# Eight key spreads per batch moved from VectorE to GpSimd in a fused attention kernel

## What was changed

The four spreads of the keys' high part and the four of the low part become `tensor_scalar` operations of GpSimd, issued four places later in its program, after its copies for `vb3` and ahead of its work on `csum` and `em`. The spreads of the queries stay on VectorE. The start places of the maxima are written out as lists that hold the same places as the formulas did (6 to 28, and 42 to 68). `affine` gets a wait on its own last operation.

```diff
-AT_PROJECT, AT_QUERIES, AT_KEYS = (1, 5), (1, 6), (1, 8)
+AT_PROJECT, AT_QUERIES, AT_KEYS = (1, 5), (1, 6), (1, 12)
...
 # GpSimd
+                def spread_keys(part):
+
+                    if part == 0:
+                        pool.wait_ge(S.hi_cast, 4)
+                        if prev is None:
+                            after(pool, "ln_h1")
+                        if cur is not None:
+                            pool.wait_ge(S.k_in[2], 48)
+                            pool.wait_ge(S.k_in[3], 48)
+                    else:
+                        pool.wait_ge(S.lo_cast, 4)
+                    src = k_hl[:, part, :].rearrange("p (g j) -> p g j", g=G)
+                    for i in range(4):
+                        ins = pool.tensor_scalar((k4hi, k4lo)[part][:, :, i, :], src, head_of_row[:, i:i + 1], None, ALU.mult)
+                    done_sem = (S.k4hi_done, S.k4lo_done)[part]
+                    ins.then_inc(done_sem, 1)
+                    pool.wait_ge(done_sem, 1)
...
                     pool.tensor_tensor(hb, hb, rows_sb[:, 3:4, :].to_broadcast([P, TB, D]), ALU.add).then_inc(S.h_ready, 1)
+                    pool.wait_ge(S.h_ready, 1)
...
                     if nxt is not None:
+                        if i - at(AT_KEYS) in (0, 1):
+                            spread_keys(i - at(AT_KEYS))
...
 # VectorE
-                def spread_keys(part):
-
-                    if part == 0:
-                        dve.wait_ge(S.hi_cast, 4)
-                        spread(lambda i: k4hi[:, :, i, :], k_hl[:, 0, :].rearrange("p (g j) -> p g j", g=G), S.k4hi_done)
-                    else:
-                        dve.wait_ge(S.lo_cast, 4)
-                        spread(lambda i: k4lo[:, :, i, :], k_hl[:, 1, :].rearrange("p (g j) -> p g j", g=G), S.k4lo_done)
...
-                        if i - at(AT_KEYS) in (0, 1):
-                            spread_keys(i - at(AT_KEYS))
```

More of the change, by code:

```diff
@@ L139 @@
 AT_ADD_DEN, AT_ADD_NUM = (3, 14), (3, 14)
-START_1, STEPS_1 = (0, 6), 23
-START_0, STEPS_0 = (2, 2), 28
+FIRST_1 = (6, 7, 8, 9, 10, 11, 12, 13, 14, 15, 16, 17, 18, 19, 20, 21, 22, 23, 24, 25, 26, 27, 28)
+FIRST_0 = (42, 43, 44, 45, 46, 48, 49, 50, 51, 52, 54, 55, 56, 57, 59, 60, 61, 62, 63, 65, 66, 67, 68)
 FILL = (0, 0, 0, 0, 0, 0, 0, 0, 0, 0, 0, 2, 0, 0, 0, 0, 0, 0, 0, 0, 0, 0, 0, 0, 0, 0, 0, 0, 0, 0, 0, 0, 0, 0, 0, 0, 0, 0, 0, 0, 0, 0, 0, 0, 3, 0, 1, 0, 0, 0, 0, 0, 0, 0, 0, 0, 0, 0, 0, 0, 0, 0, 0, 0, 0, 0, 0, 0, 0, 0, 0, 0, 0, 0, 0, 0, 0, 0, 0, 0)
@@ L161, in maxima @@
         for c in range(MAX_CHUNKS):
-            places[1, c] = at(START_1) + STEPS_1 * c // MAX_CHUNKS
+            places[1, c] = FIRST_1[c]
     if nxt:
         for c in range(MAX_CHUNKS):
-            places[0, c] = at(START_0) + STEPS_0 * c // MAX_CHUNKS
+            places[0, c] = FIRST_0[c]
     return places
```

## The program it belongs to

```python
smask = (np.bitwise_and(i[:, None], i[None, :]) == 0)
h = x + _pos_encoding(Sx, Dx)
def layer(h, p):
    q = (h @ wq + bq_).reshape(Bx, Sx, H, HD).transpose(0, 2, 1, 3)
    k = (h @ wk + bk_).reshape(Bx, Sx, H, HD).transpose(0, 2, 1, 3)
    v = (h @ wv + bv_).reshape(Bx, Sx, H, HD).transpose(0, 2, 1, 3)
    scores = jnp.einsum('bhqd,bhkd->bhqk', q, k) * scale
    scores = scores * smask
    a = jax.nn.softmax(scores, axis=-1)
    att = jnp.einsum('bhqk,bhkd->bhqd', a, v)
    att = att.transpose(0, 2, 1, 3).reshape(Bx, Sx, Dx) @ wo + bo_
    h = _ln(h + att, g1, be1)
    ff = jax.nn.gelu(h @ w1 + b1_, approximate=False) @ w2 + b2_
    h = _ln(h + ff, g2, be2)
    return (h, None)
```

## The kernel as it stood

| | before |
|---|---|
| median of 3 executions | 1632.13 us (1628.17 to 1632.24) |
| profiled execution, its own time | 1628.99 us |
| span of its trace | 1627.2 us |
| TensorE (PE) busy | 1245.8 us, 77% |
| VectorE (DVE) busy | 1273.5 us, 78% |
| ScalarE (ACT) busy | 959.8 us, 59% |
| GpSimd (POOL) busy | 438.8 us, 27% |
| chain of waits that ended last | PE 45%, DVE 30%, ACT 9%, issue 9%, DMA 5% |

### Its profile

One profiled execution on the slowest core, in us unless ns is written; L12 is line 12 of the kernel. 1 busy time (PEld: TensorE's weight loads), 2 busy tenths in 40 slices (PEclk: granted clock), 3 DMA queues, 4 the chain that ended last, 5 costly groups with the idle time before them and its releaser, 6 DMA issues.

```text
span 1627.2 us, 30836 instructions
## 1 busy us (share of the span) xinstructions
PE 1245.8 (77%) x10950; PEld 894.7 (55%) x10950; DVE 1273.5 (78%) x2498; ACT 959.8 (59%) x1739; POOL 438.8 (27%) x638
## 2 busy tenths in 40 slices
PE   3588787788777787687787787878868878877774
PEld 2246565555555565555555556556646556565454
DVE  6789769869769868868968958967976986986875
ACT  5366566566557557556656646656646656664641
POOL 6311421421322312312412412222132142132324
PEclk8689899899899799989989979979979998988886
DMA  3333303304303203212121230230430330320000
GB/s 71 94 68 91 67 2 69 68 1 91 69 1 69 60 9 80 47 33 49 27 63 42 51 68 12 59 68 1 90 69 1 70 68 1 91 63 1 2 30 26
DMA packets 62339, 78.93 MB, mean 49 GB/s; under 512 B 10248, under 2 KB 49176, under 8 KB 57308
## 3 DMA queue, kind: packets, MB, share of 16 engines
q1 hardware_dynamic: 62176, 76.79, 21.2%
HBM read 11.36 MB, written 2.10 MB: 8 GB/s over the span
## 4 chain that ended last, share of the span: by engine, by line
PE 45%; DVE 30%; ACT 9%; issue 9%; DMA 5%; SPq 1%; POOL 0%; DVEq 0%; ACTq 0%; POOLq 0%
DVE plo L1512 9%; PE sums L766 6%; PE s L873 6%; DVE mx L1493 6%; PE s L730 5%; PE s L749 5%; PE work L883 5%; DMA km<-xn 4%; ACT probs L1025 3%; PE sums L760 3%; DVE stats L1357 2%; PE work L817 2%; PE work L845 2%; DVE hid L1466 2%; PE work L640 2%
## 5 line engine op out<-in xcount | busy, mean ns | idle before, releaser
L1025 ACT ACTIVATE probs<-s 128x512 f32<-128x512 f32 (+1 forms) x768 | 436.2, 575 | 385.2 <-PE s L749 368.3
L1512 DVE TENSOR_TENSOR plo<-probs 128x512 bf16<-128x512 f32 (+1 forms) x768 | 543.7, 725 | 115.3 <-ACT probs L1025 96.9
L1493 DVE TENSOR_REDUCE mx<-s 128x1 f32<-128x512 f32 (+3 forms) x600 | 346.5, 593 | 137.4 <-PE s L730 132.2
L749 PE MATMUL s<-qs,ks 128*128 128x128 f16 (+4 forms) x1584 | 304.9, 279 | 67.9 <-ACT probs L1025 35.0
L730 PE MATMUL s<-km,xq 68*128 68x128 f16 (+5 forms) x1584 | 230.2, 253 | 94.6 <-DVE mx L1493 71.3
L766 PE MATMUL sums<-probs,vbw 128*128 128x128 bf16 (+4 forms) x2208 | 263.5, 233 | 11.4 <-ACT probs L1025 7.1
L766 PE MATMUL sums<-plo,vbw 128*128 128x128 bf16 (+4 forms) x2208 | 254.7, 230 | 0.0
L730 PEld LDWEIGHTS s<-km,xq 68*128 68x128 f16 x1584 | 122.6, 117 | 200.8 <-DVE mx L1493 117.9
L749 PEld LDWEIGHTS s<-qs,ks 128*128 128x128 f16 x1584 | 129.2, 101 | 125.6 <-ACT probs L1025 61.5
L766 PEld LDWEIGHTS sums<-probs,vbw 128*128 128x128 bf16 x2208 | 159.1, 100 | 59.4 <-issue 21.6
L1194 POOL TENSOR_SCALAR rstd<-mv 128x4 f32<-128x4 f32 (+1 forms) x58 | 15.6, 269 | 572.0 <-DVE mv L1360 571.7
(11 more groups left out here) (146 smaller groups left out, 1872.6 us busy)
## 6 DMA issues: line engine op xcount, KB each, us to landing
ks<-hid SPq DMA_DIRECT2D x96, 256.0 KB, 4.2
xq<-hid SPq DMA_DIRECT2D x48, 256.0 KB, 3.9
ks<-k4lo SPq DMA_DIRECT2D x48, 256.0 KB, 3.8
qs<-q_hl SPq DMA_DIRECT2D x144, 64.0 KB, 2.9
km<-xn SPq DMA_DIRECT2D x24, 128.0 KB, 4.9
w_sb<-in_w SPq DMA_DIRECT2D x12, 256.0 KB, 3.7
rows_sb<-in_rows SPq DMA_DIRECT2D x6, 256.0 KB, 3.7
h<-in_x SPq DMA_DIRECT2D x2, 512.0 KB, 4.4
```

What stands on the lines that cost most here:

```text
L749: mm = pe.matmul(dst if f == 0 else packed(dst, f, 5), ks[:, u, f, :, :].rearrange("p i j -> p (i j)"), rhs, start=True, stop=True)
L1025: act.activation(probs[:, ph.buffer(n), 0:used], s2[:, c % 2, 0:used], ACT.Exp, scale=SCALE).then_inc(S.p_ready, 1)
L1493: ins = dve.tensor_reduce(mx[:, s, g:g + k], s1[:, c % 2, at:at + k * n].rearrange("p (k n) -> p k n", n=n), AX_X, ALU.max)
L1512: dve.tensor_tensor(plo[:, ph.buffer(n), 0:used], w, high, ALU.subtract).then_inc(S.lo_ready, 1)
```

## Forecast, written ahead of the run

VectorE was taken to bound the kernel around the key spreads. Holds of 6.6 us less 3.35 us and 0.94 us lose 2.3 us per phase, 25 us over 11; with the long-operation risk, 1660 us, range 1618 to 1705.

## Timing with the edit

The edit cost 2.2% of the run time.

| | before | after |
|---|---|---|
| median | 1630.97 us (1628.17 to 1632.24, four runs) | 1672.15 us (1654.64 to 1681.11, four runs) |
| ratio to before, with its 95% interval | | 1.0219 (1.0139 to 1.0299) |
| profiled execution, its own time | 1628.99 us | 1673.79 us |
| span of its trace | 1627.2 us | 1672.0 us |
| PE busy | 1245.8 us | 1274.8 us |

The kernel became slower. The median takes in all four runs; the ratio leaves out the one of 1681.11 us, which lies over 1.5% above the fastest and counts as a slow one. VectorE lost 96 spreads and is still busy for longer. GpSimd grew by 290 us.

The account below looks back on a forecast made before the run.

Parts of the forecast that it names:

- The prediction's sum: Per phase with attention: holds of VectorE less removed work and idle time, 2.3 us lost, 25 us over 11 phases.
- 6.6 us of holds: VectorE's subtractions beside the moved key spreads: six held 1.1 us each per phase by GpSimd's operations.
- 3.35 us of work spared: Key spreads taken from VectorE: 1.68 + 1.67 us per phase, only part of which could show.
- 0.94 us of idle time: VectorE's existing idle time before the first maxima pass, subtracted from the holds in each phase.
- Its other branch, for long operations: If GpSimd's spread operations took near 2.4 us each: up to 8 us lost per phase, 90 us.
- The price of a spread on GpSimd: One-input operation over 1024 columns, scaled from a copy: estimated 1.3 us each, 10 us for eight.
- the gain at 1 us: Part of VectorE's removed work that shows before the first maxima: about 1 us in each of 11 phases.
- a hold of 2.28 us by one of the products: Evidence for holds: one VectorE subtraction beside GpSimd's product took 2.28 us, against 0.57 each in a row.

## Afterwards

### Why the prediction held, and where its mechanism did not

The forecast was 1660 us, between 1618 and 1705, slower with a chance of 0.7; the kernel took 1672.15 us. Time and direction were right. The main cause was another one than the prediction named, and that the time came so near was in part luck. The prediction's sum was 6.6 us of holds less 3.35 us of work spared and 0.94 us of idle time. The holds by spreads ahead of the products measured about 3.4 us in one phase: by the same sum, no loss at all. Its other branch, for long operations, put up to 90 us of loss, some 1720 us; the spreads were longer than it assumed there (2.84 us against 2.4). The loss of 41 to 48 us came in the main from a term that neither branch has.

- **The main cause.** The eight spreads take 24.4 us on GpSimd, and its two products over 1024 columns stand behind them in its queue. In one phase they began 5.4 us after their input was ready. There they held two neighbouring subtractions of VectorE for 5.13 us instead of 1.3; TensorE idled 4.59 us, and its granted clock fell from 1.00 to 0.50. Before, the products held two subtractions as well, for 4.29 us in all, but one at a time, and the clock stayed at 1.00. Up to the last maxima a phase took 55.6 us before and 58.2 to 58.6 with the pair held; in the one phase after the change whose products missed the pair, with all its spreads on GpSimd, it took 55.9. With the products alone made late, and every spread left on VectorE, the kernel took 1653.60 us, 26 us over the 1628.00 of before. With all spreads on GpSimd and the products let past that pair, it took 1647.27 us against 1675.59 on the same chip. Either way the meeting of products and pair is worth more than half of the loss of 41 to 48 us.

- **The clock is part of it.** With TensorE fed 20 filler matmuls during its wait, the pair was held as long as ever (5.14 us), the clock stayed at 1.00, and the kernel took 1653.00 us. In phases with the held pair the end of the maxima came about 1.1 us earlier, some 7 us over six such phases (an estimate); in three other phases of that run the products missed the pair, and part of the gain comes from these. Without the filler the clock was 0.50 in the 3 us behind the wait.

- **The price of a spread on GpSimd was mis-sized.** The prediction scaled a copy of 4096 columns (4.07 us) down to 1.0 us and took 1.3 us. A spread took 2.84 us at the median and 3.05 in the mean, even longer than a product with two inputs (2.37 us). It took as long, 2.83 us, where VectorE did little but reduce maxima from PSUM beside it. The Trainium skill, on the page "GPSIMD Engine Reference", section "Engine selection", calls one-input work on GpSimd "roughly line-rate". The copy agrees with that, with 1.0 ns per column; the spread, 2.8 ns per column, does not, and the measurement decides.

- **The hold by spreads was real, but smaller than put.** The prediction counted six holds of 1.1 us, 6.6 us per phase. In one phase ten subtractions beside the spreads took 7.36 us, where at 0.57 each they would take 5.7; the later single ones add about 1.7 us up to the products. Together that is 3.4 us, about what VectorE was spared. The phase whose products missed the pair took 124.0 us against 123.2 before, with all its spreads on GpSimd. With only the low part there the kernel took 1634.53 us, 0.47% over before. With three of the spreads run later, behind the products, and no pair held, the kernel took 1650.68 us, 23 us over before: where a spread runs matters, too. The Trainium skill, same page, section "Key points", says that GpSimd shares its SBUF interfaces with VectorE, in contention with instructions that have two SBUF inputs or run in a 2-port mode. The trace agrees: the subtractions, with two SBUF inputs, stretch, and the maxima of 512 columns, read from PSUM, take 0.66 to 0.69 us, beside GpSimd's work or not.

- **What VectorE was spared gained nothing, as the prediction nearly said.** It removed 3.35 us per phase and put the gain at 1 us, since the first maxima wait for a transfer of keys that the moved spreads don't feed. The trace shows less still: from the first query cast to those maxima it is 17.50 us before and 17.55 after in the mean of ten phases, or 17.3 without the one phase where they came 2 us late.

- **The step that was missing.** The prediction asked what the new operations do to VectorE while they run, and not what stands behind them in GpSimd's program. It had a hold of 2.28 us by one of the products in its rows, as proof that holds exist, and did not ask where those products would go: 5 us later in a phase, onto the pair.

What stays open: about 20 us, 1.2%, remain when the products are let past the pair. In that run they still hold a subtraction for 2.55 us and a short one for 1.57 us and the clock still falls to 0.50; spreads that run after the first maxima hold others. With three spreads put behind the products, which then began as early as before, the kernel took 1650.68 us, so the holds by spreads are a part. How the rest divides was not measured, nor why the stretch behind the last maxima grew from 12.3 to 13.4 us, nor what lets the products miss the pair in some phases. The wait added in `affine` was not run alone; it was there when the kernel with only the low part on GpSimd took 1634.53 us.

### What to carry to other kernels

Work given to an engine with 27% busy time is not free if something behind it in the same queue has a right moment: find what stands behind the insertion, when its input is ready, and what it collides with if it runs later. Price the operation from rows of the same operation on the same engine, or count it as unknown; a copy was no measure for a multiplication by a column. And where a hold moves to a place at which TensorE runs dry, as here for 4.6 us, read the granted clock behind the gap and add the slow matmuls to its price.

### What the runs showed of the hardware that was not expected

- GpSimd's `tensor_scalar` with a per-partition factor over 128x1024 f16 took 2.84 us at the median, its two-input products over 128x1024 f32 2.35 to 2.59 us.
- A spread on GpSimd does not hold VectorE's two-input operations for its whole length: ten subtractions got through in 7.36 us beside spreads of about 3 us each. The products do nearly that: two subtractions took 5.13 us beside products of 2.35 and 2.45 us. The hold goes both ways: with four spreads on GpSimd, the one that ran beside ten subtractions in a row took 6.75 us.
- A wait of TensorE of 4.30 us behind a held pair was followed by a granted clock of 0.50 for the next 3 us, with no transfer running.
